# Expert outputs weighted channel-major on VectorE with gating rows broadcast through DRAM, softmax keys packed in ten pieces per pair of steps, and four groups of four batches

**Profile.** One profiled execution on the slowest core, in us unless ns is written; L12 is line 12 of the kernel. 1 busy time (PEld: TensorE's weight loads), 2 busy tenths in 40 slices (PEclk: granted clock), 3 DMA queues, 4 the chain that ended last, 5 costly groups with the idle time before them and its releaser, 6 DMA issues.

```text
span 385.9 us, 7236 instructions
## 1 busy us (share of the span) xinstructions
PE 348.6 (90%) x2128; PEld 303.8 (79%) x2128; DVE 279.3 (72%) x766; ACT 287.7 (75%) x650; POOL 249.3 (65%) x296
## 2 busy tenths in 40 slices
PE   0588388699899999999999999999999999999994
PEld 0476267599889899998888888888888887787873
DVE  6866998998898979588899987756745353846313
ACT  1313475479689789978787998788888878899992
POOL 2831747359856666486476766575677566799782
PEclk9956779869999999999999999999999999999999
DMA  7441545651044035112003403204230000000000
GB/s 217 135 120 48 152 129 144 170 123 56 27 101 99 0 98 115 56 48 65 11 0 89 102 10 105 75 11 100 90 94 0 2 1 0 2 0 29 3 0 27
DMA packets 23465, 25.58 MB, mean 66 GB/s; under 512 B 13601, under 2 KB 18177, under 8 KB 23426
## 3 DMA queue, kind: packets, MB, share of 16 engines
q1 hardware_dynamic: 23426, 25.12, 24.3%
HBM read 18.70 MB, written 6.41 MB: 65 GB/s over the span
## 4 chain that ended last, share of the span: by engine, by line
PE 79%; DVE 11%; issue 3%; ACT 3%; DMA 3%; SPq 0%; DVEq 0%; ACTq 0%
PE bank_o L1222 10%; PE bank_z L1262 8%; PE bank_y L1277 8%; PE bank_y L1279 7%; PE bank_z L1264 7%; PE bank_y L1278 7%; PE bank_z L1263 7%; PE bank_m L1205 5%; PE bank_m L1290 3%; PE bank_m L1150 3%; PE bank_m L1177 3%; PE bank_m L1151 3%; PE bank_s L1197 2%; DVE resid L1114 2%; PE bank_m L1141 1%
## 5 line engine op out<-in xcount | busy, mean ns | idle before, releaser
L602 POOL TENSOR_TENSOR hid_lo<-hid,hid_hi 128x512 fp32r<-128x512 f32 (+1 forms) x160 | 171.3, 1078 | 78.0 <-ACT hid L789 74.2
L785 ACT ACTIVATE hid_hi<-bank_z,pk 128x512 fp32r<-128x512 f32 (+1 forms) x160 | 97.0, 606 | 18.9 <-PE bank_z L1264 11.7
L789 ACT ACTIVATE hid<-bank_z,pk 128x512 f32<-128x512 f32 (+1 forms) x160 | 96.9, 606 | 0.0
L1262 PE MATMUL bank_z<-x_hi,w_lo 128*128 128x512 f32 (+1 forms) x160 | 63.3, 395 | 0.7 <-DVE x_lo L888 0.4
L1277 PE MATMUL bank_y<-hid_hi,w_lo 128*128 128x512 f32 (+1 forms) x160 | 61.1, 382 | 1.4 <-ACT yT L802 1.3
L1114 DVE SCALAR_TENSOR_TENSOR resid<-bank_m,gates,resid 128x128 f32<-128x128 f32 x128 | 36.5, 343 | 29.5 <-PE bank_m L1290 28.5
L1264 PE MATMUL bank_z<-x_hi,w_hi 128*128 128x512 f32 (+1 forms) x160 | 56.4, 353 | 0.0
L1263 PE MATMUL bank_z<-x_lo,w_hi 128*128 128x512 f32 (+1 forms) x160 | 56.3, 352 | 0.0
L1279 PE MATMUL bank_y<-hid_lo,w_hi 128*128 128x512 f32 (+1 forms) x160 | 55.8, 349 | 0.0
L1278 PE MATMUL bank_y<-hid_hi,w_hi 128*128 128x512 f32 (+1 forms) x160 | 55.7, 348 | 0.0
L1222 PEld LDWEIGHTS bank_o<-vbd,probT 128*128 128x128 f32 x384 | 49.1, 194 | 1.8 <-issue 0.5
(11 more groups left out here) (121 smaller groups left out, 656.9 us busy)
## 6 DMA issues: line engine op xcount, KB each, us to landing
k_stack<-k_spill SPq DMA_DIRECT2D x16, 308.0 KB, 3.8
w_raw<-w SPq DMA_DIRECT2D x16, 256.0 KB, 3.2
q_stack<-q_spill SPq DMA_DIRECT2D x8, 384.0 KB, 3.7
k_stack<-k_spill SPq DMA_DIRECT2D x16, 154.0 KB, 3.9
q_spill<-q_parts SPq DMA_DIRECT2D x8, 256.0 KB, 2.2
ctx<-ctxT SPq DMA_DIRECT2D x16, 115.5 KB, 3.6
k_spill<-k_parts SPq DMA_DIRECT2D x64, 19.2 KB, 2.1
resid<-x SPq DMA_DIRECT2D x8, 128.0 KB, 4.2
```

The source lines that it names most:

```text
L602: nc.gpsimd.tensor_tensor(hid_lo[:, i % HIDS, 0:n], hid[:, i % HS, 0:n], hid_hi[:, i % HIDS, 0:n].bitcast(F32), ALU.subtract).then_inc(hid ...
L785: nc.scalar.activation(hid_hi[:, i % HIDS, 0:n], z, ACT.Relu, bias=bias)
L789: nc.scalar.activation(hid[:, i % HS, 0:n], z, ACT.Relu, bias=bias).then_inc(hid_ready, 1)
L1262: mm(z, w1_lo[:, at], hi, start=True, stop=False)
```

**Starting point.**

| | before |
|---|---|
| median of 3 runs | 388.37 us (387.56 to 389.41) |
| profiled execution: time | 388.0 us |
| its span in the profile | 385.9 us |
| PE busy | 348.6 us (90%) |
| PEld busy | 303.8 us (79%) |
| DVE busy | 279.3 us (72%) |
| ACT busy | 287.7 us (75%) |
| POOL busy | 249.3 us (65%) |
| mean granted clock | 0.949 |

**Reference program.**

```python
x = x + rwkv_mixing(layernorm(x))            # scan over the 128 tokens
# cross-attention
q, k, v = heads(xn @ Wq), heads(context @ Wk), heads(context @ Wv)
attn = softmax(where(mask, q @ k.T * scale, -max))
x = x + (attn @ v) @ Wo
# experts, E = 8, D = 128, F = 512, all experts computed for every token
gates = entmax_bisect(xt @ Wr + br); gates = where(gates > 1e-9, gates, 0)
h = relu(einsum('td,edf->etf', xt, W1) + b1)
y = einsum('etf,efd->etd', h, W2) + b2
x = x + einsum('etd,te->td', y, gates)
```

**Patch.** Groups are four of four batches. The expert output stays channel-major: VectorE reads `bank_y`, adds the bias and multiplies by a gate row that is the same on all 128 partitions. Those rows are made once a group: the gates are transposed on TensorE, copied by ScalarE, stored to DRAM, and read back with a broadcast for each expert (256 KB in SBUF, ring of three). VectorE sums the eight experts of a group in `total_sb`, which TensorE turns token-major once a group. ScalarE no longer moves `bank_y`. In attention the keys of eight heads are arranged as four blocks of two heads' first 64 keys and one block of eight heads' last 13 keys, so two steps have five transposes and five matmuls with the values where they had six; the exponentials work on such pairs of steps. All the tables of places are new.

```diff
-SIZES = (2, 2, 4, 4, 4)
+SIZES = (4, 4, 4, 4)
...
+MA, MB = 64, M - 64
+HA, HB = P // MA, 8
+NV = 2
+VP = NV * P
+PAIR = 2 * QH
+A1 = PAIR * MA
...
+                if st[0] == "post":
+                    rows = E * SIZES[st[1]]
+                    wait_moved(sp, st)
+                    sp.dma_start(gate_rows[st[1], 0:rows * T].rearrange("(r t) -> r t", t=T), gatesT[0:rows, :])\
+                        .then_inc(gate_out, 16)
+                if st[0] == "lend":
+                    i, n = E * st[1] + st[2], tok(st[1])
+                    sp.wait_ge(gate_out, 16 * (st[1] + 1))
+                    if i >= LENT:
+                        sp.wait_ge(y_ready, i - LENT + 1)
+                    sp.dma_start(lent[:, i % LENT, 0:n], gate_rows[st[1]:st[1] + 1, st[2] * n:(st[2] + 1) * n]
+                                 .broadcast_to([P, n])).then_inc(gate_in[i % LENT], 16)
...
             def scores(st):                                   # ScalarE
                 u = NQ * START[st[1]] + st[2]
-                act.wait_ge(scores_read, u + 1)
-                pr = prob[:, u % PROBS, 0:SQ]
-                nc.scalar.activation(pr, pr, ACT.Exp).then_inc(exp_ready, 1)
+                act.wait_ge(scores_read, u // 2 * 2 + 2)
...
+                if u % 2 == 0:
+                    src, dst = src[:, :, 0:MA], dst[:, 0:A1]
+                else:
+                    src, dst = src[:, :, MA:M], dst[:, A1:A1 + PAIR * MB]
+                nc.scalar.activation(dst.rearrange("p (h m) -> p h m", h=PAIR), src, ACT.Exp).then_inc(exp_ready, 1)
...
-            def down(st):                                     # ScalarE
...
-                nc.scalar.activation(yT[:, i % 2, 0:n], bank_y[:, 0:n], ACT.Identity,
-                                     bias=part("b2")[:, e:e + 1]).then_inc(y_ready, 1)
+            def post(st):
+                wait_full(act, st)
...
+                moved(nc.scalar.activation(gatesT[0:rows, :], shared_bank(st)[0:rows, 0:T], ACT.Copy), st)
...
             def gated(st):                                    # VectorE
-                src = shared_bank(st)
-                for b in range(SIZES[g]):
-                    r = resid[:, START[g] + b, :]
-                    ins = v.scalar_tensor_tensor(r, src[:, b * C:(b + 1) * C], gates[:, g % 2, b, e:e + 1], r,
-                                                 ALU.mult, ALU.add)
-                moved(ins, st)
+                dve.wait_ge(y_full, i + 1)
+                dve.wait_ge(gate_in[i % LENT], 16 * (i // LENT + 1))
...
+                dst = (y_gated if e else total_sb)[:, 0:n]
+                v.scalar_tensor_tensor(dst, bank_y[:, 0:n], part("b2")[:, e:e + 1], lent[:, i % LENT, 0:n],
+                                       ALU.add, ALU.mult).then_inc(y_ready, 1)
+                dve.wait_ge(y_ready, i + 1)
+                if e:
+                    v.tensor_tensor(total_sb[:, 0:n], total_sb[:, 0:n], dst, ALU.add).then_inc(summed, 1)
+                    dve.wait_ge(summed, (E - 1) * g + e)
+
+            def total(st):
...
+                moved(v.tensor_tensor(r, r, by_batch(shared_bank(st)[:, 0:tok(g)]), ALU.add), st)
...
             def turn_probs(st):                               # TensorE
-                for k in range(KT):
+                for k in range(2 + n % 2):
...
             def probs_v(st):                                  # TensorE
-                w = QH * (HD + 1)
-                for k in range(KT):
+                w = HD + 1
+                for k in range(QH // HA):
+                    at = slice((q * QH + k * HA) * w, (q * QH + (k + 1) * HA) * w)
+                    ins = mm(outputs()[:, at], probT[:, n % 3, k * P:(k + 1) * P], vbd[:, i % 3, at],
+                             start=(q == 0 and k == 0), stop=False)
+                if n % 2:
+                    at = slice((q - 1) * QH * w, (q + 1) * QH * w)
+                    ins = mm(outputs()[:, at], probT[:, n % 3, 2 * P:3 * P],
+                             vbd[:, i % 3, H * w + at.start:H * w + at.stop], start=False, stop=(q == NQ - 1))
...
-            def gated(st):                                    # TensorE
-                for b in range(SIZES[st[1]]):
-                    ins = nc.tensor.transpose(shared_bank(st)[:, b * C:(b + 1) * C],
-                                              yT[:, n % 2, b * T:(b + 1) * T], ident)
+            def post(st):
+                fill_done(nc.tensor.transpose(shared_bank(st)[0:rows, 0:T], gates[:, g % 2, 0:rows], ident), st)
+            def total(st):
+                pe.wait_ge(summed, (E - 1) * (g + 1))
+                for b in range(SIZES[g]):
+                    ins = nc.tensor.transpose(shared_bank(st)[:, b * C:(b + 1) * C], total_sb[:, b * T:(b + 1) * T],
+                                              ident)
```

More of the change, by code:

```diff
@@ L40 @@
 CTX_RING = 4
-PROBS = 3
+LENT = 3
+PROBS = 4
 HC = QH * HD
@@ L55 @@
 _at = 0
-for _name, _n in (("ident", P), ("vmask", KT * H), ("cols", 5), ("wkT", C), ("wvT", C),
+for _name, _n in (("ident", P), ("vmask", NV * H), ("cols", 5), ("wkT", C), ("wvT", C),
                   ("wrT", C), ("woT", C), ("Wq", C), ("Wo", C), ("Wr", E), ("b1", NS), ("b2", E)):
@@ L63 @@
 SHARED = ("turn", "key", "value", "receptance", "mixed", "query", "context", "turn_probs",
-          "turn_heads", "attended", "router", "gated")
+          "turn_heads", "attended", "router", "post", "total")
 MIXING = ("key", "value", "maximum", "receptance", "weighted", "scan_den", "scan_num", "denominator", "receive",
@@ L69 @@
 ATTENTION_PARTS = ("scores", "turn_probs", "probs_v")
-EXPERTS = ("router", "support", "gates", "store")
-EXPERTS_PARTS = {"hidden": NS, "down": NS, "gated": E}
+EXPERTS = ("router", "support", "gates", "post", "total", "store")
+EXPERTS_PARTS = {"hidden": NS, "down": NS, "lend": E, "gated": E}
 def instances(kind):
@@ L113 @@
     "sync": {
[L114 to L120, removed]
+        "replicate": (0, 1, 2, 7, 14, 29, 32, 36, 40, 54, 55, 56, 79, 80, 84, 87),
@@ new lines @@
+        "load": (3, 5, 8, 9, 12, 15, 17, 19, 21, 22, 27, 30, 33, 34, 41, 48),
+        "keys": (4, 6, 18, 25, 28, 37, 39, 50, 57, 64, 67, 77, 83, 93, 96, 102),
+        "stack": (10, 11, 20, 26, 31, 42, 43, 51, 58, 66, 72, 78, 86, 94, 103, 106),
+        "query": (13, 23, 35, 47, 62, 74, 88, 104),
+        "ask": (16, 24, 38, 49, 63, 75, 91, 105),
+        "post": (44, 68, 89, 109),
+        "lend": (45, 46, 52, 53, 59, 60, 61, 65, 69, 70, 71, 73, 76, 81, 82, 85, 90, 92, 95, 97, 99, 101, 107, 108,
+            110, 111, 112, 113, 114, 115, 116, 117),
@@ L121 @@
+        "store": (98, 100, 118, 119),
     },
     "gpsimd": {
[L123 to L128, removed]
@@ L139 @@
+        "denominator": (7, 13, 23, 29, 49, 77, 109, 136),
+        "split": (8, 10, 11, 14, 15, 16, 20, 21, 26, 27, 30, 31, 34, 37, 38, 68),
+        "stats1": (12, 18, 32, 36, 65, 92, 120, 146),
+        "stats2": (25, 28, 33, 35, 50, 59, 72, 76, 91, 100, 115, 118, 140, 145, 160, 161),
+        "hidden": (40, 41, 42, 44, 45, 46, 47, 48, 51, 52, 53, 54, 55, 56, 57, 60, 61, 62, 63, 64, 66, 67, 69, 70,
[5 rows of a table added]
+        "support": (43, 83, 126, 164),
     },
     "scalar": {
-        "turn0": (0, 12, 16, 28, 32, 45, 293, 334),
@@ L142 @@
[L142 to L157, removed]
@@ new lines @@
+        "value": (2, 16, 31, 35, 102, 184, 255, 296),
+        "receptance": (3, 17, 23, 32, 99, 200, 260, 303),
+        "exp": (4, 5, 7, 9, 13, 18, 19, 20, 30, 36, 49, 50, 58, 59, 64, 75, 115, 117, 131, 132, 167, 169, 189, 190,
+            251, 256, 257, 259, 298, 304, 309, 314),
+        "keys": (10, 11, 27, 63, 65, 80, 96, 137, 150, 188, 201, 237, 263, 288, 297, 328),
+        "split": (14, 15, 21, 28, 29, 33, 37, 44, 55, 66, 79, 81, 95, 100, 103, 156),
+        "turn1": (25, 47, 84, 129, 179, 229, 287, 337),
@@ new lines @@
+        "query": (26, 52, 86, 133, 181, 231, 289, 339),
+        "scores": (38, 39, 42, 43, 48, 51, 53, 57, 68, 69, 72, 77, 83, 85, 88, 89, 106, 107, 108, 110, 118, 119, 127,
+            128, 148, 149, 152, 155, 162, 163, 173, 174, 194, 196, 204, 205, 212, 214, 220, 221, 241, 247, 249, 252,
+            253, 258, 270, 272, 302, 305, 307, 308, 315, 316, 323, 324, 349, 350, 354, 355, 356, 359, 361, 362),
+        "turn_probs": (40, 41, 45, 46, 54, 56, 60, 62, 70, 73, 74, 78, 90, 91, 92, 94, 109, 112, 116, 120, 125, 130,
+            136, 138, 153, 154, 160, 165, 168, 170, 177, 178, 199, 202, 206, 207, 215, 217, 225, 226, 248, 250, 254,
+            262, 264, 268, 273, 274, 306, 310, 312, 313, 318, 319, 325, 326, 352, 353, 357, 358, 360, 363, 364, 365),
@@ L176 @@
+        "turn_heads": (61, 67, 82, 97, 134, 145, 175, 185, 218, 234, 269, 277, 321, 332, 366, 367),
+        "turn2": (71, 76, 87, 101, 142, 159, 187, 193, 230, 243, 276, 281, 331, 338, 369, 370),
+        "hidden": (104, 111, 113, 114, 122, 123, 124, 126, 135, 139, 140, 141, 144, 146, 147, 151, 157, 158, 161,
[6 rows of a table added]
+        "post": (121, 209, 290, 373),
     },
```

(155 more changed lines are left out.)

99 lines of the change are left out of this document (30 added, 69 removed), and 64 rows, old and new, of the table PLACES.

**Estimate beforehand.** TensorE was taken to bound the kernel: first expert step at about 98 us, the other 260 us with 3 to 4 us idle ending at 362, 6 to 8 us more, span near 370; predicted 372 us, 363 to 384 in 8 of 10 cases.

**Outcome.** Slower: a run takes 5.0% more time than it did.

The changed kernel takes 407.52 us (median of 4 runs, 405.96 to 409.33) against 388.12 us, a ratio of 1.050 with a 95% interval of 1.044 to 1.055: 19.4 us slower, where 16 us faster was forecast. The profiled execution has a span of 406.4 us against 385.9, and a mean granted clock of 0.895 against 0.949.

What follows compares the result with a forecast made beforehand.

Steps and rivals of the forecast that it cites:

- Work taken off TensorE comes off the time nearly one for one.: Whole kernel after the start: TensorE's slices are nearly all full, so its saved work, about 31 us, shortens the time.
- the first expert step at about 98 us, with some 58 us of TensorE's work done by then: Start of the kernel: experts wait for four attended batches, not two, so begin at about 98 us instead of 76.7.
- 3 to 4 us of idle: Behind the first expert step: TensorE's other 260 us of work, with 3 to 4 us of idle, end at 362 us.
- its tail: End of the kernel: the last weighting, sum, turn, addition and store add 6 to 8 us after 362 us.
- the forecast span of 370: Whole kernel: a span near 370 us, for a time near 372 us.
- the strongest way to be slower: Experts: VectorE frees single bank_y, each of 32 holding TensorE 1 us longer; time near 400 us; chance of slower 0.08.
- experts start 10 us later still: Start of the experts, second part of the slower case: 10 us later than the forecast's about 98 us.
- The sum of what is saved: TensorE's work: transposes of expert outputs, value matmuls and probability transposes save together about 31 us, leaving some 318 us.
- The turns of expert outputs: TensorE: 112 of 128 transposes of expert outputs go, at 0.16 us each, some 17 us.
- one sixth of the group's busy time: Attention on TensorE: one of six value matmuls and probability transposes go, 8.0 us and 5.4 us.
- VectorE's sum: VectorE: 36.5 us swapped for 32 weightings and 28 sums at 0.69 us, some 41 us, about even.

**Why the prediction was wrong.**

The main cause, shown: making the first experts wait for four batches instead of two costs 19.9 us by itself. The kernel before with groups of 4, 4, 4, 4 as its only change took 406.9 us against 387.0, while the whole change took 407.5 against 388.1. Its steps kept the places of the old orders; what fresh orders for this grouping alone would give back was not tried.

**"Work taken off TensorE comes off the time nearly one for one."** With the new key packing alone, every place as before and no wait for a neighbour, this held: TensorE was busy 13.3 us less and the kernel took 12.4 us less. It failed where the order of the work changed. The expert matmuls, with 256 and 512 columns, were what TensorE did between the dependent small steps of attention. Before, 20 hidden steps and 17 steps back, of 256 columns, lay between 76.7 us and the second group's router at 109.8 us: some 13 us of TensorE's time, at the 0.115 us that passes from one such matmul to the next at full clock. After, the fourth batch is through attention at about 111 us, no sooner, although TensorE had nothing else to do.

**The step that failed: "the first expert step at about 98 us, with some 58 us of TensorE's work done by then", and behind it only "3 to 4 us of idle".** The forecast counted that stretch as if TensorE ran at full speed. It ran at a granted clock of 0.50, which is 1.2 GHz, from 54 to about 108 us, on transposes, projections, scores and value matmuls with 18 and 72 columns, though its busy share was above 80%. The first expert step came at 111.6 us. Busy time multiplied by the clock puts TensorE at 47 us of full-speed work by 110 us instead of 58 by 98 (in this measure the kernel before had done 54 by 98 us). Behind the first expert step TensorE was busy for 268.5 us, not 260, and stood idle for 26.3, not the 10 to 12 that the forecast had with its tail. So of the 36 us between the forecast span of 370 and the measured 406.4, some 14 are the late start, 8 the work left behind it and 14 idle time.

That the clock mattered was shown by adding 73 thrown-away matmuls of 512 columns before the first expert step: the clock went to 0.97 and then 1.00, and the kernel took 404.1 us, no longer than without them, in spite of about 17 us more work. With 25 of them the clock was at 0.50 from 70 to 110 us, the first expert step came 4.3 us later, and the time was 409.4 us. The clock is not all of it: with the 73 the first expert step still came at 108.9 us, and the router's step behind the fourth batch starts at 109.8 us in the kernel before and at 103.9 with the grouping alone. The forecast start at 98 us was sooner than either.

The Trainium skill, "TensorE: Matmul & The Clock Gate", section "What's actually happening", says that the array's clock is gated to one of two rates according to how busy it has been lately. The traces agree on the two levels (0.50 and 1.00); in them a busy share of 80 to 90% by the profile did not mean the higher one.

**The idle behind the first expert step.** From 112 to 400 us TensorE waits about 20 us after and 1.8 us before. The largest is 4.3 us in the last group: the gates' transpose now stands in TensorE's own list, so all matmuls behind it wait for VectorE's chain of small operations, where before only VectorE needed the gates. The wait for VectorE to free `bank_y`, which I had named as the strongest way to be slower, is only 3.0 us, 7 times, where that rival had 1 us for each of 32 experts. It had the sign right and the mechanism wrong; its "experts start 10 us later still" fits the start, at 111.6 us against the 98 of the forecast. Its terms add up to 414 us (372 + 32 + 10) and not to the 400 that it names, so that the measured 407.5 lies near it is luck.

**The sum of what is saved was right in size, and in part by luck.** The turns of expert outputs lost 16.8 us of busy time, as forecast. For the packing, one sixth of the group's busy time was 8.0 us for the value matmuls and 5.4 for the transposes, 13.4 together. Measured with the packing alone, without waits for the neighbour and in the old orders, the value matmuls lose 6.8 us (48.1 to 41.3), the transposes 3.3 (32.5 to 29.2), and the context's value projection, two blocks instead of three, which I had left out, 4.5 (16.8 to 12.3); TensorE's whole busy time falls by 13.3 us and the time by 12.4. The value matmuls lose by their count alone: one record takes 0.129 us of busy time in that kernel, with 18 and 72 columns, and 0.125 us before, with 36. In the changed kernel the busy time stayed at 348.2 us because the stretch from 54 to 108 us ran at half the clock. Busy time multiplied by the clock fell there from some 334 to some 316 us; why by 18 us and not by 30 is not shown.

**VectorE's sum was too low.** The forecast put 41 us on weighting and summing; 28 weightings are 20.9 us, four more at 0.75 us are 3.0, and the sums are 30.2, so 54 us. VectorE's busy time rose by 4.4 us in all (279.3 to 283.7) and it did not become the limit; what these 13 us cost by themselves was not isolated.

**What stays open.** Groups of four (+19.9 us) and packing without waits for the neighbour (-12.4 us) leave about 12 us that the weighting, the exponentials in pairs and the new orders add together, if effects add, which is not shown. The weighting was not isolated: put back into the new orders it took 473.6 us, and that measured the places given to the old steps. Groups of 2, 2, 4, 4, 4 with all the rest of the change were not tried, since that needs new orders throughout. How the 19.9 us of the grouping split between the clock and the missing overlap isn't settled either: by busy time times clock, the kernel with the grouping alone is 8 us of full-speed work behind at 120 us and 16 us behind at 240, after waits and a lower clock between 180 and 210 us.

**What to carry to other kernels.**

Before batching a dense stage into larger groups, ask what its matmuls were filling: a first group that is small is there to give TensorE dense work early, and losing that can cost more than the saved instructions. Cost a stretch by busy time multiplied by granted clock, and not by busy time, cost narrow matmuls by the gap from one start to the next, and do not add the busy times of groups whose records overlap. In fixed per-engine orders a step that newly waits for its neighbour, or newly sits on the bounding engine, has to be priced as a wait for everything behind it; the same packing was 23.6 us slower where steps waited for their neighbour and 18 places were moved for it, and 12.4 us faster with neither.

**What the runs showed of the hardware.**

TensorE at a busy share of 80 to 90% kept a granted clock of 0.50 for over 50 us, from 54 to about 108 us, while it did fp32 transposes, projections, scores and value matmuls of 18 and 72 columns. With 73 matmuls of 512 columns strewn over the stretch the clock was 0.93 from 60 to 70 us and 1.00 from there on; with 25 of them it was 0.81 from 60 to 70 us and 0.50 from 70 to 110.

A VectorE operation whose two inputs both lie in SBUF can wait out a whole GpSimd operation. In the last group's chain of gates (start, length, engine, line, operation):

```profile
346.01 1.17 DVE L1097 TENSOR_TENSOR inside<-inside,xs 128x32 f32<-128x32 f32 x1
...
349.59 1.21 DVE L1111 TENSOR_TENSOR mean<-mean,root 128x4 f32<-128x4 f32 x1 [1.13 <-POOL root L661]
350.83 0.19 DVE L1112 TENSOR_TENSOR xs<-xs,mean 128x32 f32<-128x32 f32 x1
```

```profile
345.79 1.34 POOL L618 TENSOR_TENSOR hid_lo<-hid,hid_hi 128x512 fp32r<-128x512 f32 x1 [3.46 <-ACT hid L815]
...
349.52 1.26 POOL L618 TENSOR_TENSOR hid_lo<-hid,hid_hi 128x512 fp32r<-128x512 f32 x1
```

The first two end when GpSimd's operation does, at 347.1 and 350.8 us; the third, with nothing beside it, takes 0.19 us. The new sum of experts also has two inputs in SBUF: 0.69 us at its fastest, 1.08 us in the mean and 1.82 us at its longest. The Trainium skill, "SBUF — State Buffer", section "SBUF: two separate sides", says that VectorE, with two SBUF inputs, and GpSimd take a shared pair of ports as an exclusive lock for a whole instruction; this trace agrees.
